# Layer norm, windowed attention and a gated product on eight cores: products of zeros ahead of the first transposes, one weight load issued later, ten buffers for stored blocks

## Chip, cores and metric

The kernel runs on the 8 cores of one Trainium2 chip. The metric is the device time in microseconds of the slowest core. A die has four cores (0 to 3 and 4 to 7). The cores share nothing but the chip: each has its own rows and loads all weights itself.

## What is computed

```
xn = layernorm(x)                                # x: [1, 8192, 2048] f32
q, k, v = xn @ Wq.T, xn @ Wk.T, xn @ Wv.T        # 16 heads of 128
scores = 30 * tanh(q k / sqrt(128) / 30)         # row i sees keys j with j <= i and i - j < 1024
s = (softmax(scores) @ v) @ Wo.T
bw = sign(W) * mean(|W|) of each output row      # W = ffn weight; sign is +1 at 0
g = silu(xn @ bw.T + bias)
y = x + s * g
```

## The kernel before, in words

Each core owns 1024 of the 8192 rows and also needs the 1024 rows ahead of them for keys and values, so it normalizes 2048 rows: 16 blocks of 128 rows, called x0 to x15 here. Weights are cast from f32 to bf16 by the transfer itself, issued on GpSimd's queue, into `wring`, five slots of 1 MB of source each (`load`, line 219). Blocks of x, stored blocks and most other transfers are issued on SyncE's queue.

**First stage.** SyncE issues the loads of x0 to x5 at once, 1 MB each (line 172); the load of x(t) for t of 6 and up waits until x(t-6) is normalized. VectorE takes the statistics of a block (lines 531 to 536), GpSimd the power and the normalized bf16 block `xn_tm` (lines 227 to 234), TensorE transposes it with 16 products against the identity (`x_transpose`, line 309), ScalarE copies the two halves to `xn_fm` (`x_evict`, line 463). GpSimd issues Wv of group 0 before all this (line 223), Wk after x1, Wq after x7. TensorE's first work is x0 and x1, then projection tiles T0 to T19 of group 0 with the transposes of one or two blocks behind each (`follow0`): T0 (values, 32 products with 256 columns), transposes of x2 and x3, T1 (values), x4, T2 (keys), x5, T3, x6, T4, x7, T5 and so on. T1 needs all four blocks x0 to x3 in `xn_fm`, T2 needs Wk.

**Middle.** Groups 1 to 7 (two heads each): 20 tiles a group, 8 of keys, 8 of values, 4 of queries, between them the scores of the group before (`scores`, line 347) and its products with the values (`values`, line 369). VectorE evicts the tiles and does masks and normalization (`masks` and `norm`, called by `attention` on VectorE), ScalarE tanh and exp. The order is written out by hand in each engine's program.

**Feed-forward stage.** Tiles T160 to T195: for each of four column blocks one tile with the row means of |W| (line 435, from `diag`, which VectorE fills in `diagonals`, line 552) and eight tiles with the signs of W (line 443).

**Output stage.** 32 tiles n = 0 to 31 (T196 on) of 16 products with 512 columns (line 456). VectorE multiplies a tile with the gate into `om` (line 667) and adds the block of x, `xr`, into `out_st` (line 672); SyncE stores `out_st` (line 211) and then issues the load of `xr` for tile n + 12 (line 203). Four buffers `out_st`, twelve of `xr`, two tiles of PSUM. GpSimd issues the five last loads of Wo beside it.

Lines that say how the stage ends on each engine:

```
            e.wait_ge(R["xr_ld"][n % NXR], 16 * (n // NXR + 1))
            if n >= 4:
                e.wait_ge(R["y_st"][n % 4], 16 * (n // 4))
```

Of the kernel before, what the change touches and what calls it, by code (L numbers as in the profile page):

```python
# [7 lines left out]
F32 = mybir.dt.float32  # L8
# [3 lines left out]
ALU = mybir.AluOpType  # L12
# [10 lines left out]
NXB = 6  # L23
NXT = 4
NW = 5
NXR = 12
VP = 130

SEMS = (
    "ident_ld", "const_ld", "half_set", "x_st", "x_mv", "x_rstd", "x_nmr", "xn_done", "xtr_mm", "xev",  # L30
    "ones_set", "proj_mm", "ev_act", "ev_dve", "s_mm", "tanh_done", "exp_done", "mask_done",
    "pv_mm", "rc_done", "norm_done", "o_tr", "abs_row", "abs_sum", "diag_set", "sgn_done", "bias_half", "u_done",
    "th_done", "z_done", "out_done", 
)
SEM_RINGS = {"x_ld": NXB, "w_ld": NW, "bias_ld": 4, "nat_ld": 1, "xr_ld": NXR, "y_st": 4}


def build_nc():
    nc = bass.Bass("TRN2", target_bir_lowering=False)

    xs = nc.dram_tensor("xs", [SLAB, D], F32, kind="ExternalInput").ap()
# [26 lines left out]
    stats = nc.alloc_sbuf_tensor("stats", [128, 2, 24], F32)  # L68
    mv = nc.alloc_sbuf_tensor("mv", [128, 16, 6], F32)
    nat = nc.alloc_sbuf_tensor("nat", [128, 1024], F32)  # L70
    mhalf = nc.alloc_sbuf_tensor("mhalf", [128, 1], F32)
    asum = nc.alloc_sbuf_tensor("asum", [128, 2, 16], F32)
    alpha_b = nc.alloc_sbuf_tensor("alpha_b", [128, 512], F32)
# [2 lines left out]
    def at(t):  # L76
        return nc.lookup_mloc(t).addr
# [7 lines left out]
    diag = nc.alloc_sbuf_tensor_at("diag", [128, 4, 128], F32, offset=at(k_fm[0]) + 6144)  # L85
    ubuf = nc.alloc_sbuf_tensor_at("ubuf", [128, 2, 512], F32, offset=at(v_aug[0]))
    tbuf = nc.alloc_sbuf_tensor_at("tbuf", [128, 2, 512], F32, offset=at(v_aug[0]) + 4096)

    xr = [nc.alloc_sbuf_tensor_at(f"xr{i}", [128, 512], F32,
                                  offset=at(k_fm[1]) + 2048 * i if i < 4 else at(ebuf) + 2048 * (i - 4))  # L90
          for i in range(NXR)]
    out_st = nc.alloc_sbuf_tensor_at("out_st", [128, 4, 512], F32, offset=at(v_aug[1]))
    om = nc.alloc_sbuf_tensor_at("om", [128, 2, 512], F32, offset=at(q_fm[1]))

    pr_ps = nc.alloc_psum_tensor("pr_ps", [128, 2, 512], F32)
# [37 lines left out]
    def w_v(g):  # L133
        return 3 * g + 1
# [33 lines left out]
    def prog_sync(e):  # L168
        for t in range(16):
            if t >= NXB:  # L170
                e.wait_ge(S["xn_done"], t - NXB + 1)
            e.dma_start(out=xbuf[t % NXB][:], in_=xs[x_row(t):x_row(t) + 128, :]).then_inc(R["x_ld"][t % NXB], 16)
        e.dma_start(out=bias0[:], in_=biasb[:, 0:512]).then_inc(R["bias_ld"][0], 16)
        def nat_load(k):

            if k >= 1:
                e.wait_ge(S["abs_row"], k)
            e.dma_start(out=nat[:], in_=wfr[(k // 2) * 128:(k // 2) * 128 + 128,
                                           (k % 2) * 1024:(k % 2) * 1024 + 1024]).then_inc(R["nat_ld"][0], 16)

        for U in range(32):
            if U < 28:

                k = 5 * (U // 4) + (0 if U % 4 == 0 else U % 4 + 1)
                if k < 32:
                    nat_load(k)
                if U % 4 == 0 and k + 1 < 32:
                    nat_load(k + 1)
            e.wait_ge(S["norm_done"], U + 1)
            if U >= 1:  # L190
                e.wait_ge(S["o_tr"], 16 * U)
            g, h, qB = U // 4, (U // 2) % 2, U % 2
            e.dma_start(out=o_fm[:, 2 * g + h, qB * 512:qB * 512 + 512].rearrange("p (j q) -> p j q", q=128),
                        in_=o_nm[:, U % 2].rearrange("p j d -> p (j d)"),
                        transpose=True).then_inc(S["o_tr"], 16)
            if U == 27:

                for ob in range(1, 4):
                    e.dma_start(out=bias_sb[:, ob - 1], in_=biasb[:, ob * 512:ob * 512 + 512]).then_inc(
                        R["bias_ld"][ob], 16)  # L200
        def xr_load(n):
            ob, tc = n // 8, n % 8
            e.dma_start(out=xr[n % NXR][:], in_=xs[1024 + tc * 128:1024 + tc * 128 + 128,
                                                   ob * 512:ob * 512 + 512]).then_inc(R["xr_ld"][n % NXR], 16)

        for n in range(NXR):
            xr_load(n)
        for n in range(32):
            ob, tc = n // 8, n % 8
            e.wait_ge(S["out_done"], n + 1)  # L210
            e.dma_start(out=y[tc * 128:tc * 128 + 128, ob * 512:ob * 512 + 512],
                        in_=out_st[:, n % 4]).then_inc(R["y_st"][n % 4], 16)
            if n + NXR < 32:
                xr_load(n + NXR)
        for i in range(4):
            e.wait_ge(R["y_st"][i], 16 * 8)

    def prog_gpsimd(e):
        def load(n, src):
            e.dma_start(out=w_tile(n), in_=src.rearrange("p a b -> p (a b)")).then_inc(R["w_ld"][n % NW], 16)  # L220

        e.memset(mhalf[:], -0.5).then_inc(S["half_set"], 1)
        load(w_v(0), wv[0])
        e.wait_ge(S["half_set"], 1)
        for t in range(16):
# [72 lines left out]
        load(w_o(3, 1), wo[3, :, 8:16])  # L298

    def prog_tensor(e):  # L300
        e.wait_ge(S["ident_ld"], 16)

        def bank_free(T):
# [86 lines left out]

        for t in range(2):
            x_transpose(t)
        for T in range(20):
            if T == 0:
                e.wait_ge(R["w_ld"][w_v(0) % NW], w_val(w_v(0)))
# [62 lines left out]
    def prog_scalar(e):  # L460
        e.dma_start(out=ident[:], in_=identh).then_inc(S["ident_ld"], 16)

        def x_evict(t):
            for half in range(2):
                e.wait_ge(S["xtr_mm"], 2 * t + half + 1)
                e.copy(xn_fm[:, 8 * half:8 * half + 8, x_row(t):x_row(t) + 128],  # L466
                       tp(t)[:, 1024 * half:1024 * half + 1024].rearrange("p (a b) -> p a b", b=128)).then_inc(
                    S["xev"], 1)
# [56 lines left out]
        gate(31)  # L525

    def prog_vector(e):
        for t in range(16):
            e.wait_ge(R["x_ld"][t % NXB], 16 * (t // NXB + 1))
            for c in range(4):  # L530
                m = e.bn_stats(stats[:, t % 2, 6 * c:6 * c + 6], xbuf[t % NXB][:, 512 * c:512 * c + 512])  # L531
            m.then_inc(S["x_st"], 1)
            e.wait_ge(S["x_st"], 2 * t + 1)
            e.bn_aggr(mv[:, t, 0:2], stats[:, t % 2]).then_inc(S["x_st"], 1)
            e.wait_ge(S["x_st"], 2 * t + 2)
            e.tensor_scalar(mv[:, t, 5:6], mv[:, t, 1:2], EPS, None, ALU.add).then_inc(S["x_mv"], 1)
# [59 lines left out]
        for g in range(1, NG):  # L596
            p = g % 2
            for t in range(20):
                T = 20 * g + t
                e.wait_ge(S["proj_mm"], T + 1)  # L600
                if t < 8:
                    oc, nb = t // 4, t % 4
                    m = e.tensor_copy(k_fm[p][:, oc, nb * 512:nb * 512 + 512], pr_ps[:, T % 2])  # L603
                elif t < 16:
                    j = t - 8
                    m = e.tensor_copy(v_aug[p][:, 2 * j:2 * j + 2, :, 0:128],  # L606
                                      pr_ps[:, T % 2].rearrange("p (c h d) -> p c h d", c=2, h=2))
                else:
                    oc, qb = (t - 16) // 2, (t - 16) % 2
                    m = e.tensor_copy(q_fm[p][:, oc, qb * 512:qb * 512 + 512], pr_ps[:, T % 2])  # L610
                m.then_inc(S["ev_dve"], 1)
                attention(g - 1, t)
                if t in (3, 6, 9, 13, 18):
                    k = 5 * (g - 1) + (3, 6, 9, 13, 18).index(t)
                    if k < 32:
                        abs_rows(k)
                if g == 7:
                    if t == 9:
                        e.wait_ge(S["abs_row"], 32)
                        e.tensor_tensor(asum[:, 0], asum[:, 0], asum[:, 1], ALU.add).then_inc(S["abs_sum"], 1)  # L620
                    elif t in (10, 11):
                        signs(0, t - 10)
                    elif t == 19:
                        e.wait_ge(S["abs_sum"], 1)

                        e.wait_ge(S["s_mm"], 18 * 7)
                        diagonals(0)

        def gate(n):
            e.wait_ge(S["th_done"], n + 1)  # L630
# [29 lines left out]
        for n in range(32):  # L660
            ob, tc = n // 8, n % 8
            T = T_out(n)
            e.wait_ge(S["proj_mm"], T + 1)
            e.wait_ge(S["z_done"], n + 1)
            if n >= 2:
                e.wait_ge(S["out_done"], n - 1)
            e.tensor_tensor(om[:, n % 2], pr_ps[:, T % 2], zview(tc, ob), ALU.mult).then_inc(S["ev_dve"], 1)  # L667
            e.wait_ge(R["xr_ld"][n % NXR], 16 * (n // NXR + 1))
            if n >= 4:
                e.wait_ge(R["y_st"][n % 4], 16 * (n // 4))  # L670
            e.wait_ge(S["ev_dve"], T - 19)
            e.tensor_tensor(out_st[:, n % 4], om[:, n % 2], xr[n % NXR][:], ALU.add).then_inc(S["out_done"], 1)  # L672

    with contextlib.ExitStack() as stack:
        S = {name: stack.enter_context(nc.semaphore(name)) for name in SEMS}
# [56 lines left out]
```

## Time and profile before

| | us |
|---|---|
| median of 3 runs | 969.45 |
| all three | 973.01, 969.42, 969.45 |
| the profiled execution, its own time | 974.33 |
| its span (slowest core, 5) | 972.8 |
| spans of the cores, 0 to 7 | 965.8, 971.9, 962.8, 971.9, 963.6, 972.8, 970.8, 964.7 |
| TensorE busy in the span of core 5 | 930.4 |

The span is the time from the first to the last instruction of a core; the execution's own time is 1.5 us longer. Busy time counts matmuls whose ends are modelled, so it is a measure of how seldom TensorE has nothing to do, not of its speed. PE is TensorE's matmul, PEld its weight load, DVE VectorE, ACT ScalarE, POOL GpSimd, SP SyncE; an SPq or POOLq in front of a transfer is the queue that issues it.

### The profile page before, as it was taken

What the parts mean: (1) busy time and instruction counts of PE and PEld (TensorE: products, weight loads), DVE (VectorE), ACT (ScalarE), POOL (GpSimd) and SP (SyncE); (2) the same over time, 40 slices, a digit from 0 to 9 for tenths busy, and PEclk for the clock granted to TensorE, in tenths of its full rate; (3) what the DMA queues carried; (4) which work ended last, traced back from release to release, by engine and by line L of the source; (5) the groups of instructions that cost most, each with busy time, mean ns of one, the idle gap of its engine ahead of it and who ended that gap; (6) DMA issues with size and microseconds to landing.
All of it is one profiled execution on the core that took longest, in us unless ns stands there. A gap on an engine that the chain in (4) does not pass through costs nothing.

```text
span 972.8 us, 16290 instructions; the slowest of 8 cores (962.8 to 972.8 us)
## 1 busy us (share of the span) xinstructions
PE 930.4 (96%) x6432; PEld 572.7 (59%) x6432; DVE 352.0 (36%) x749; ACT 355.0 (36%) x373; POOL 117.7 (12%) x129
## 2 busy tenths in 40 slices
PE   0799999999999999999999999999999999999898
PEld 0666548756854875685487558648745554444343
DVE  3662023223332322333232233323236555333343
ACT  1355154434435443443545344354436631100000
POOL 2673000000000000000000000000013434400000
PEclk9999999999999999999999999999999999999899
DMA  8997084343243435324443433333240536489941
GB/s 228 291 288 142 1 152 81 61 98 68 54 81 83 79 59 103 71 50 76 88 78 59 103 67 54 75 88 56 38 93 6 93 59 175 82 149 191 219 144 76
DMA packets 40522, 98.73 MB, mean 101 GB/s; under 512 B 20224, under 2 KB 20480, under 8 KB 33280
## 3 DMA queue, kind: packets, MB, share of 16 engines
q0 software_dynamic: 5760, 41.95, 27.0%
q1 hardware_dynamic: 34112, 55.59, 20.4%
q8 instruction: 52, 0.85, 0.4%
q10 hardware_dynamic: 576, 0.17, 0.1%
q14 instruction: 22, 0.18, 0.1%
HBM read 127.05 MB, written 8.39 MB: 139 GB/s over the span
## 4 chain that ended last, share of the span: by engine, by line
PE 91%; DMA 6%; DVE 1%; ACT 1%; issue 1%; POOL 0%; DVEq 0%; SPq 0%; ACTq 0%; POOLq 0%
PE pr_ps L333 23%; PE pr_ps L323 23%; PE pr_ps L342 11%; PE pr_ps L443 11%; PE pr_ps L456 7%; PE o_ps L377 7%; PE s_ps L362 5%; DMA y<-out_st 4%; DMA xbuf<-xs 2%; PE s_ps L315 1%; PE s_ps L365 1%; ACT xn_fm L466 1%; DVE om L667 0%; PE pr_ps L435 0%; DVE out_st L672 0%
## 5 line engine op out<-in xcount | busy, mean ns | idle before, releaser
L475 ACT ACTIVATE s_ps<-s_ps 128x1024 f32<-128x1024 f32 x144 | 145.4, 1010 | 348.9 <-PE s_ps L362 206.3
L333 PE MATMUL pr_ps<-wring,xn_fm 128*128 128x256 bf16 x2048 | 236.7, 275 | 5.9 <-ACT xn_fm L466 5.9
L323 PE MATMUL pr_ps<-xn_fm,wring 128*128 128x512 bf16 x1024 | 231.0, 379 | 0.0
L333 PEld LDWEIGHTS pr_ps<-wring,xn_fm 128*128 128x128 bf16 x2048 | 200.9, 99 | 37.5 <-issue 6.4
L323 PEld LDWEIGHTS pr_ps<-xn_fm,wring 128*128 128x128 bf16 x1024 | 99.2, 98 | 111.6
L481 ACT ACTIVATE ebuf<-s_ps 128x1024 bf16<-128x1024 f32 x144 | 147.6, 1025 | 21.2 <-ACT s_ps L475 0.8
L456 PE MATMUL pr_ps<-wring,o_fm 128*128 128x512 bf16 x512 | 113.4, 385 | 5.3 <-DVE om L667 5.2
L342 PE MATMUL pr_ps<-xn_fm,wring 128*128 128x512 bf16 x512 | 114.6, 379 | 0.0
L443 PE MATMUL pr_ps<-wring,xn_fm 128*128 128x512 bf16 x512 | 113.6, 379 | 0.1
L603 DVE CAST k_fm<-pr_ps 128x512 bf16<-128x512 f32 x56 | 38.7, 692 | 181.2 <-PE pr_ps L323 181.2
L606 DVE CAST v_aug<-pr_ps 128x512 bf16<-128x512 f32 x56 | 38.7, 692 | 145.3 <-PE pr_ps L333 145.3
L456 PEld LDWEIGHTS pr_ps<-wring,o_fm 128*128 128x128 bf16 x512 | 50.6, 99 | 67.9 <-issue 9.4
L443 PEld LDWEIGHTS pr_ps<-wring,xn_fm 128*128 128x128 bf16 x512 | 49.7, 98 | 58.1 <-issue 0.3
L342 PEld LDWEIGHTS pr_ps<-xn_fm,wring 128*128 128x128 bf16 x512 | 49.6, 98 | 57.8
L362 PE MATMUL s_ps<-q_fm,k_fm 128*128 128x512 bf16 (+3 forms) x288 | 80.7, 344 | 0.0
L377 PEld LDWEIGHTS o_ps<-v_aug,ebuf 128*128 128x128 bf16 x1152 | 67.9, 97 | 7.8 <-issue 1.5
L377 PE MATMUL o_ps<-v_aug,ebuf 128*128 128x129 bf16 x1152 | 70.6, 219 | 0.9 <-DVE ebuf L576 0.9
L531 DVE BATCH_NORM_STATS2 stats<-xbuf 128x6 f32<-128x512 f32 x64 | 39.6, 681 | 29.8 <-DMA xbuf<-xs 29.8
L610 DVE CAST q_fm<-pr_ps 128x512 bf16<-128x512 f32 x28 | 19.4, 692 | 67.0 <-PE pr_ps L342 67.0
L275 POOL TENSOR_TENSOR ubuf<-ubuf,bias_sb 128x512 f32<-128x512 f32 x24 | 36.3, 1512 | 56.7 <-DVE ubuf L653 54.8
L667 DVE TENSOR_TENSOR om<-pr_ps,xn_fm 128x512 f32<-128x512 f32 x32 | 22.1, 691 | 53.9 <-PE pr_ps L456 53.9
L315 PE MATMUL s_ps<-ident,xn_tm 128*128 128x128 bf16 x256 | 18.4, 230 | 23.7 <-POOL xn_tm L234 23.7
(44 smaller groups left out, 440.8 us busy)
## 6 DMA issues: line engine op xcount, KB each, us to landing
xbuf<-xs SPq DMA_DIRECT2D x16, 1024.0 KB, 18.3
nat<-wfr SPq DMA_DIRECT2D x32, 512.0 KB, 5.6
wring<-wv POOLq DMA_DIRECT2D x8, 1024.0 KB, 11.2
wring<-wk POOLq DMA_DIRECT2D x8, 1024.0 KB, 10.7
wring<-wq POOLq DMA_DIRECT2D x8, 1024.0 KB, 10.9
wring<-wf POOLq DMA_DIRECT2D x8, 1024.0 KB, 9.9
wring<-wo POOLq DMA_DIRECT2D x8, 1024.0 KB, 16.9
xr<-xs SPq DMA_DIRECT2D x32, 256.0 KB, 10.4
```

Of the source, the lines that this page charges most:

```text
L323: m = e.matmul(pr_ps[:, T % 2], w[:, dk, oc * 128:oc * 128 + 128], xn_fm[:, dk, nb * 512:nb * 512 + 512], start=(dk == 0), stop=(dk == 15))
L333: m = e.matmul(pr_ps[:, T % 2, c * 256:c * 256 + 256], xn_fm[:, dk, rows:rows + 128], w[:, dk], start=(dk == 0), stop=(dk == 15))
L342: m = e.matmul(pr_ps[:, T % 2], w[:, dk, oc * 128:oc * 128 + 128], xn_fm[:, dk, 1024 + nb * 512:1024 + nb * 512 + 512], start=(dk == 0), s ...
L362: m = e.matmul(bank[:, 0:cut], k_fm[p][:, h, (kc + s) * 128:(kc + s + 1) * 128], q_fm[p][:, h, q0:q0 + cut], start=True, stop=True)
L377: m = e.matmul(o_ps[:, j, 0:129], ebuf[:, 9 * qB + slot_of(c), j * 128:j * 128 + 128], v_aug[p][:, 4 * qB + c, h, 0:129], start=(c == j), ...
L443: m = e.matmul(pr_ps[:, T % 2], xn_fm[:, dk, 1024 + tc * 128:1024 + tc * 128 + 128], w_half(w_f(ob, dk // 8))[:, dk % 8], start=(dk == 0), ...
L456: m = e.matmul(pr_ps[:, T % 2], o_fm[:, dk, tc * 128:tc * 128 + 128], w_half(w_o(ob, dk // 8))[:, dk % 8], start=(dk == 0), stop=(dk == 15))
L475: e.activation(s_ps[:, b:b + 2], s_ps[:, b:b + 2], AF.Tanh, scale=float(SCALE / CAP)).then_inc(S["tanh_done"], 1)
L481: e.activation(ebuf[:, 2 * k:2 * k + 2], s_ps[:, b:b + 2], AF.Exp, scale=float(CAP)).then_inc(S["exp_done"], 1)
L531: m = e.bn_stats(stats[:, t % 2, 6 * c:6 * c + 6], xbuf[t % NXB][:, 512 * c:512 * c + 512])
L603: m = e.tensor_copy(k_fm[p][:, oc, nb * 512:nb * 512 + 512], pr_ps[:, T % 2])
L606: m = e.tensor_copy(v_aug[p][:, 2 * j:2 * j + 2, :, 0:128], pr_ps[:, T % 2].rearrange("p (c h d) -> p c h d", c=2, h=2))
```

## The change

It does six things. VectorE first sets 512 columns of `q_fm[0]` to zero, and TensorE multiplies them with themselves: 40 products with 512 columns before x0, 16 between x0 and x1, 4 behind x1, all into `o_ps`, which nothing reads before it is written again. ScalarE copies one column of the zeros first. GpSimd issues Wv of group 0 only when x0 has landed. VectorE fills `diag` for the first column block one step earlier, at t = 18 of group 7, ahead of the masks of that step. `out_st` has ten buffers, in memory that is free by then. `xr` has eight, so the load behind store n is that of tile n + 8.

```diff
-NXR = 12
+NXR = 8
+NY = 10
...
-SEM_RINGS = {"x_ld": NXB, "w_ld": NW, "bias_ld": 4, "nat_ld": 1, "xr_ld": NXR, "y_st": 4}
+SEM_RINGS = {"x_ld": NXB, "w_ld": NW, "bias_ld": 4, "nat_ld": 1, "xr_ld": NXR, "y_st": NY}
...
+    warm = nc.alloc_sbuf_tensor("warm", [128, 1], F32)
...
-    xr = [nc.alloc_sbuf_tensor_at(f"xr{i}", [128, 512], F32,
-                                  offset=at(k_fm[1]) + 2048 * i if i < 4 else at(ebuf) + 2048 * (i - 4))
-          for i in range(NXR)]
-    out_st = nc.alloc_sbuf_tensor_at("out_st", [128, 4, 512], F32, offset=at(v_aug[1]))
+    xr = nc.alloc_sbuf_tensor_at("xr", [128, NXR, 512], F32, offset=at(ebuf))
+    y_at = ([at(v_aug[1]) + 2048 * i for i in range(4)] + [at(k_fm[1]) + 2048 * i for i in range(4)]
+            + [at(q_fm[0]) + 2048 * i for i in range(2)])
+    out_st = [nc.alloc_sbuf_tensor_at(f"out_st{i}", [128, 512], F32, offset=y_at[i]) for i in range(NY)]
...
             e.dma_start(out=y[tc * 128:tc * 128 + 128, ob * 512:ob * 512 + 512],
-                        in_=out_st[:, n % 4]).then_inc(R["y_st"][n % 4], 16)
+                        in_=out_st[n % NY][:]).then_inc(R["y_st"][n % NY], 16)
             if n + NXR < 32:
                 xr_load(n + NXR)
-        for i in range(4):
-            e.wait_ge(R["y_st"][i], 16 * 8)
+        for i in range(NY):
+            e.wait_ge(R["y_st"][i], 16 * ((32 - i + NY - 1) // NY))
...
         e.memset(mhalf[:], -0.5).then_inc(S["half_set"], 1)
+
+        e.wait_ge(R["x_ld"][0], 16)
         load(w_v(0), wv[0])
...
     def prog_tensor(e):
+
+        idle = q_fm[0][:, 0, 0:512]
+        e.wait_ge(S["idle_set"], 1)
+
+        def idle_run(n):
+            for _ in range(n):
+                e.matmul(o_ps[:, 0:2].rearrange("p a b -> p (a b)"), idle[:, 0:128], idle, start=True, stop=True)
+
+        idle_run(40)
         e.wait_ge(S["ident_ld"], 16)
...
-        for t in range(2):
-            x_transpose(t)
+        x_transpose(0)
+        idle_run(16)
+        x_transpose(1)
+        idle_run(4)
...
         e.dma_start(out=ident[:], in_=identh).then_inc(S["ident_ld"], 16)
+        e.wait_ge(S["idle_set"], 1)
+        e.copy(warm[:], q_fm[0][:, 0, 0:1]).then_inc(S["act_set"], 1)
...
     def prog_vector(e):
+        e.memset(q_fm[0][:, 0, 0:512], 0.0).then_inc(S["idle_set"], 1)
...
                 m.then_inc(S["ev_dve"], 1)
+                if g == 7 and t == 18:
+                    e.wait_ge(S["abs_sum"], 1)
+
+                    e.wait_ge(S["s_mm"], 18 * 7)
+                    diagonals(0)
                 attention(g - 1, t)
...
-                    elif t == 19:
-                        e.wait_ge(S["abs_sum"], 1)
-
-                        e.wait_ge(S["s_mm"], 18 * 7)
-                        diagonals(0)
...
-            if n >= 4:
-                e.wait_ge(R["y_st"][n % 4], 16 * (n // 4))
+            if n >= NY:
+                e.wait_ge(R["y_st"][n % NY], 16 * (n // NY))
             e.wait_ge(S["ev_dve"], T - 19)
-            e.tensor_tensor(out_st[:, n % 4], om[:, n % 2], xr[n % NXR][:], ALU.add).then_inc(S["out_done"], 1)
+            e.tensor_tensor(out_st[n % NY][:], om[:, n % 2], xr[:, n % NXR], ALU.add).then_inc(S["out_done"], 1)
```

## Rows read from the trace of the kernel before

**Rows 1.** The page: its first line, and the chain that ended last by engine.

```profile
span 972.8 us, 16290 instructions; the slowest of 8 cores (962.8 to 972.8 us)
...
PE 91%; DMA 6%; DVE 1%; ACT 1%; issue 1%; POOL 0%; DVEq 0%; SPq 0%; ACTq 0%; POOLq 0%
```

**Rows 2.** Timeline of TensorE, first stage, core 5 (start, length, [idle before <- releaser]).

```profile
28.76 6.50 PE L333 MATMUL pr_ps<-wring,xn_fm 128*128 128x256 bf16 x32 [1.31 <-ACT xn_fm L466]
...
39.75 3.65 PE L333 MATMUL pr_ps<-wring,xn_fm 128*128 128x256 bf16 x32 [2.70 <-ACT xn_fm L466]
43.24 1.06 PE L315 MATMUL s_ps<-ident,xn_tm 128*128 128x128 bf16 x16
...
59.25 3.65 PE L333 MATMUL pr_ps<-wring,xn_fm 128*128 128x256 bf16 x32 [1.87 <-ACT xn_fm L466]
```

**Rows 3.** Timeline of TensorE, core 3: T1, T5, line 435, the output stage.

```profile
39.06 5.32 PE L333 MATMUL pr_ps<-wring,xn_fm 128*128 128x256 bf16 x32 [2.70 <-ACT xn_fm L466]
...
60.23 3.65 PE L333 MATMUL pr_ps<-wring,xn_fm 128*128 128x256 bf16 x32 [1.87 <-ACT xn_fm L466]
...
719.09 1.79 PE L435 MATMUL pr_ps<-diag,meanm 128*128 128x128 f32 x8 [2.01 <-DVE diag L554]
...
852.05 51.96 PE L456 MATMUL pr_ps<-wring,o_fm 128*128 128x512 bf16 x240
907.27 60.46 PE L456 MATMUL pr_ps<-wring,o_fm 128*128 128x512 bf16 x272 [3.25 <-DVE om L667]
```

**Rows 4.** Timeline of VectorE, core 5: statistics of x0, x1 and x3.

```profile
9.83 2.48 DVE L531 BATCH_NORM_STATS2 stats<-xbuf 128x6 f32<-128x512 f32 x4 [9.83 <-DMA xbuf<-xs]
18.99 2.47 DVE L531 BATCH_NORM_STATS2 stats<-xbuf 128x6 f32<-128x512 f32 x4 [6.06 <-DMA xbuf<-xs]
...
25.71 2.47 DVE L531 BATCH_NORM_STATS2 stats<-xbuf 128x6 f32<-128x512 f32 x4 [0.57 <-DMA xbuf<-xs]
```

**Rows 5.** Timeline of GpSimd, core 5: x0 normalized, and the issue of Wk.

```profile
14.27 2.05 POOL L234 TENSOR_SCALAR xn_tm<-xbuf,mv 128x2048 bf16<-128x2048 f32 x1 [0.18 <-POOL mv L229]
...
25.38 0.61 POOL L220 DMA_DIRECT2D wring<-wk  x1
```

**Rows 6.** Transfer queues of core 5 in 30 to 35 us (packets, MB, share of 16 engines).

```profile
q0 software_dynamic: 66, 0.54, 66.9%
q1 hardware_dynamic: 71, 0.52, 31.7%
```

**Rows 7.** The same in 20 to 25 us, when no weights move.

```profile
q1 hardware_dynamic: 240, 1.72, 102.9%
```

**Rows 8.** Timeline of TensorE, core 2: T5 and the output stage.

```profile
57.71 3.65 PE L333 MATMUL pr_ps<-wring,xn_fm 128*128 128x256 bf16 x32 [1.87 <-ACT xn_fm L466]
...
847.89 110.67 PE L456 MATMUL pr_ps<-wring,o_fm 128*128 128x512 bf16 x512
```

**Rows 9.** Timeline of core 5 around the end of group 7, TensorE and VectorE.

```profile
711.85 0.63 DVE L576 TENSOR_TENSOR ebuf<-ebuf,tri 128x128 bf16<-128x128 bf16 x4
...
713.89 2.21 PE L377 MATMUL o_ps<-v_aug,ebuf 128*128 128x129 bf16 x36
...
717.10 0.87 DVE L554 TENSOR_SCALAR diag<-ident,asum 128x128 f32<-128x128 bf16 x4
```

**Rows 10.** Timelines of VectorE and TensorE, core 5, output stage.

```profile
902.08 0.69 DVE L672 TENSOR_TENSOR out_st<-om,xr 128x512 f32<-128x512 f32 x1 [9.78 <-DMA y<-out_st]
...
849.58 48.69 PE L456 MATMUL pr_ps<-wring,o_fm 128*128 128x512 bf16 x224
903.52 64.74 PE L456 MATMUL pr_ps<-wring,o_fm 128*128 128x512 bf16 x288 [5.25 <-DVE om L667]
```

**Rows 11.** Loads of xr on core 5, 840 to 973 us: issue to landing.

```profile
DMA to landing us min/median/max: 4.4/10.9/23.7
```

**Rows 12.** Stores of y on core 5 in the same stretch.

```profile
DMA to landing us min/median/max: 2.4/5.8/22.6
```

**Rows 13.** Windows of core 5: 0 to 50 us (busy and count by engine, granted clock, transfers).

```profile
0.00:50.00 50.00, 22.27 (x184) 16.87 (x185) 24.73 (x52) 13.97 (x16) 22.23 (x30) 1.00 0.95 261
```

More of the change, by code:

```diff
@@ L25 @@
 NW = 5
-NXR = 12
+NXR = 8
+NY = 10
 VP = 130
 SEMS = (
-    "ident_ld", "const_ld", "half_set", "x_st", "x_mv", "x_rstd", "x_nmr", "xn_done", "xtr_mm", "xev",
+    "ident_ld", "const_ld", "half_set", "idle_set", "act_set", "x_st", "x_mv", "x_rstd", "x_nmr", "xn_done", "xtr_mm", "xev",
     "ones_set", "proj_mm", "ev_act", "ev_dve", "s_mm", "tanh_done", "exp_done", "mask_done",
@@ L202, in xr_load @@
             ob, tc = n // 8, n % 8
-            e.dma_start(out=xr[n % NXR][:], in_=xs[1024 + tc * 128:1024 + tc * 128 + 128,
+            e.dma_start(out=xr[:, n % NXR], in_=xs[1024 + tc * 128:1024 + tc * 128 + 128,
                                                    ob * 512:ob * 512 + 512]).then_inc(R["xr_ld"][n % NXR], 16)
```

## The prediction

> **What bounds the kernel now.** I read the page first: the chain that ended last is TensorE for 91%, transfers for 6% of the 972.8 us [rows 1]. So only idle time of TensorE, or time at its lower clock, can be won. The list of cores comes second (its spans are in the table above): core 2 needs 962.8 us, core 3 971.9 and core 5 972.8 for the same work. The TensorE timelines of these cores say where they part. Between T5 and the output stage core 2 takes 847.89 - 57.71 = 790.18 us, and its 512 output products run without a gap in 110.67 us, 216 ns each; 4.2 us later its span ends [rows 1, 8]. Nothing there can move but what is named below. Four places are left.
>
> Start: TensorE waits for rows. T0, 32 products, takes 6.50 us, T1, the same work, 3.65 [rows 2], and T1 5.32 on core 3 [rows 3]. A product with 256 columns thus costs 203 or 114 ns, so TensorE starts at the lower of its two levels, 1.2 instead of 2.4 GHz, and on five of eight cores (0, 1, 3, 4, 6) it falls back in the 2.70 us ahead of T1. The window view gives a granted clock of 1.00 for the first 50 us of core 5 [rows 13]; the durations contradict it, and I go by them. The Trainium skill ("TensorE: Matmul & The Clock Gate", What's actually happening) says that the throttled state is the default and that activity releases it; by the granted clock alone the zeros would bring nothing.
>
> Group 7 to feed-forward: 2.01 us idle for `diag` on every core, and on core 3 the clock drops there: line 435 takes 1.79 us, and T5 to output takes 852.05 - 60.23 = 791.82 us, 1.64 more than on core 2 [rows 3, 8].
>
> Output stage: on core 5 an add waits 9.78 us for a store out of one of four buffers; TensorE is idle for 5.25 us and comes back at the lower clock: 288 products in 64.74 us are 2.5 us over 216 ns each [rows 10]. Core 3 idles 3.25 us [rows 3]; core 2 not at all.
>
> **The change, part by part.**
>
> *Ten store buffers.* The longest store takes 22.6 us [rows 12]. Buffer n is asked for again ten tiles later, 10 x 3.46 = 34.6 us (a tile is 110.67/32, [rows 8]), instead of 13.8. The waits go. Core 5 gets 903.52 + 64.74 - 849.58 - 110.67 = 8.0 us back, core 3 907.27 + 60.46 - 852.05 - 110.67 = 5.0 [rows 3, 8, 10]. What is late next is `xr`: with eight buffers a load is issued eight tiles, 27.6 us, ahead of its add, less 1.2 us for the add and the store's issue: 26.4 us. The longest load takes 23.7 us [rows 11], so 0 us, with 2.7 us to spare and about 3 us more in the second PSUM tile. Bounds: 0 to 5 us. SyncE's ten last waits instead of four: all but the last are for stores long landed, 0 to 0.3 us, taken as 0.
>
> *diag one step earlier.* Its 0.87 us now stand before the masks, which end at 712.48 while the products that use them start at 713.89 [rows 9]: 0.5 us are left, so no cost. TensorE gets 2.01 us on every core, and cores such as 3 the 1.64 us of clock [rows 3]. Next late would be the tile itself: nothing. Bounds: 1.5 to 2.0, and 0 to 1.7.
>
> *Wv behind x0.* Weights and rows share the engines: beside a casting load x moves 0.52 MB and weights 0.54 MB in 5 us [rows 6], alone x moves 1.72 MB [rows 7]. x0 is used at 9.83 and x1 only at 18.99 [rows 4]. Without Wv I let x run at 0.34 MB/us until Wv's packets come, some 4 us after its issue (Wk, issued at 25.38, is seen in none before 29 us; [rows 5] has the issue). Then x0 lands at about 7.3 (bounds 6.5 and 9.0) and Wv starts at 11.5. By then x has 2.7 MB: x1 at 10 to 11, x2 at 16. From there x gets 0.108 MB/us: x3 at 26, Wv at 22, and Wk, which GpSimd now issues behind x1 at about 17.5, keeps weights flowing until 33: x4 at 34.5, x5 at 37.5. x3 thus comes when it does now, 25.71 [rows 4]: the load is moved, not saved. The Trainium skill ("DMA: Bandwidth & Descriptors", Issuing engines are not separate DMA queues) has all queues interleave on the same 16 engines; that is the second rival. From landing to normalized takes 14.27 + 2.05 - 9.83 = 6.5 us [rows 4, 5]. GpSimd's wait delays only Wv: its next work needs x0 too, and the issue (0.6 us, [rows 5]) lies inside the 3.3 us that VectorE needs first. SyncE's loads are not behind it.
>
> *Zeros.* 40 products are 8.6 us at 216 ns, 17.3 at double; T0 stayed low for some 27 of its products, 5.7 us ((6.50 - 3.65)/0.107, [rows 2]). I take 3 to 6 us low, so they end at 11 to 13, before x0 is normalized at about 13.8. Sixteen more take 3.5 us and end at 18, when x1 is ready; four more end at 20, beside the copies that take 1.31 us ahead of T0 [rows 2]. They delay little: 0 to 0.5 us. The clock is then high, but T0 waits for Wv until about 22, and the clock may fall again. T0 ends at 26 to 28 instead of 35.3.
>
> *What that is worth.* x3 is normalized at 32.5; 1 to 1.9 us of transposes and 1.3 of copies put T1 at 35 to 36, after an idle 5 us, so likely low: 5.3 to 6.5 us, T1's end at 41 to 42. x4, normalized at 41.0, asks for the same. Now the transposes of x4 start at 43.24 and T5 16.0 us later [rows 2]. So T5 starts at 57.0 to 58.2; for the slowest core I take 58.0 instead of 59.25 (core 5) or 60.23 (core 3). So most of a gain of 8 us at x1 is given back at x3 and x4. Bounds: 55.5 (x4 early, clock high) and 61.
>
> ScalarE's copy only moves its table load forward: 0, hidden before x0; without that cover 1.3 us. VectorE's memset: before x0, 0.
>
> *The sum* for the slowest core: 58.0 + 790.2 - 2.0 + 110.7 + 4.3 = 961.2 us of span (4.3: 4.2 on core 2, 4.5 on core 5, last product to end, [rows 1, 8, 10]). The profiled execution took 974.33 for 972.8, 1.5 over: 962.7 us, against 974.33. That execution is 4.9 over the median of 969.45; the stall at the stores varies. Core 3 without it would end at 852.05 + 110.7 + 4.2 = 967.0, with 1.5 968.5, near the lowest run. So against the median 1 us comes from the buffers, 3.6 from `diag`, 2.2 from the start.
>
> **The rivals.**
>
> *The start is better than I think* (0.10). If Wv lands by 20 and TensorE keeps its clock through both gaps, T5 starts at 55.5 to 56.5: 960 to 961 us. For it: cores 2, 5 and 7 keep the clock over 2.70 us. Against: x4.
>
> *The start gains nothing* (0.18). The bytes ahead of x4 are the same, both weights now come before it, and a low T1 (2.85 us more) eats the rest: T5 at 60 to 61, 964.7 to 965.7 us. By the Trainium skill's rule on the shared engines, taken alone, this is the case. For it: the shared engines [rows 6]. If zeros didn't raise the clock (the change not doing what it says), the result is the same within 1 us, as T0 is not what T1 waits for.
>
> *xr comes late* (0.08). Stores no longer pause, so some three more tiles (1.5 MB at 0.34 MB/us, 4.5 us) queue behind the weights: a load of 23.7 us becomes 28, VectorE waits 1.8, TensorE perhaps 0 to 2 and then the clock: 964 to 968 us.
>
> *Slower* (0.04). The same place, tiles 16 to 24: eight `xr` buffers instead of twelve. Each microsecond of a load over 26.4 + 3 = 29.4 us is one of TensorE, plus 2.5 for the clock. At 39 us it is 962.7 + 9.6 + 2.5 = 974.8. It decides from a load of 39 us, or two of 34. Against: no load took over 23.7 [rows 11], the weights' bytes are the same.
>
> **How the numbers follow.** Forecast 0.60, and the four above. A measurement of this kernel can tell about 0.5%, 4.85 us: faster is under 964.6, slower over 974.3. Faster: 0.60 + 0.10 and 0.06 of the edges of the second and third rival, 0.76; slower 0.04; same 0.20. The range runs from 959.5 (T5 at 55, less than the first rival's best) to 967.0, which takes in the second rival and most of the third.
>
> **What would show it.** Right: no wait at line 672 for a store, 512 output products in 111 us on all cores, line 435 without idle time, x1 used before 13, T0 at 22 and waiting for Wv, T1 waiting for x3's copies at 35 to 36, T5 at 57 to 58. Wrong: waits at line 672 for `xr`; T5 later than 60; products of zeros at over 400 ns throughout; a new idle time at the masks of group 6.

## The result and the profile after

The changed kernel takes 963.76 us (median of 4, 963.08 to 964.56). The kernel before took 970.98 beside it (median of 4, 969.42 to 973.01); the ratio is 0.9916, 95% interval 0.9898 to 0.9933. The profiled execution took 963.08 us with a span of 961.5. The forecast was 962.7 and 961.2. Some executions of the kernels below were disturbed and took 3 to 20% longer; every median, range and number of runs leaves them out.

The first question is whether the gain lies where the sum put it. The list of cores (span, mean granted clock) answers for the spread: the slowest and the fastest core are 2.2 us apart, before it was 10.0.

```profile
core 0: 960.7 us, clock 0.996
core 1: 959.3 us, clock 0.993
core 2: 959.9 us, clock 0.994
core 3: 961.0 us, clock 0.997
core 4: 960.4 us, clock 0.996
core 5: 960.5 us, clock 0.996
core 6: 961.5 us, clock 0.994
core 7: 960.4 us, clock 0.995
```

TensorE's timeline on core 6, the slowest, in the first stage (start, length, [idle before <- releaser]) answers to [rows 2, 3, 8]:

```profile
14.51 1.05 PE L327 MATMUL s_ps<-ident,xn_tm 128*128 128x128 bf16 x16 [1.01 <-POOL xn_tm L237]
15.61 3.40 PE L310 MATMUL o_ps<-q_fm 128*128 128x512 bf16 x15
18.85 1.06 PE L327 MATMUL s_ps<-ident,xn_tm 128*128 128x128 bf16 x16
19.74 1.03 PE L310 MATMUL o_ps<-q_fm 128*128 128x512 bf16 x4
23.97 5.32 PE L345 MATMUL pr_ps<-wring,xn_fm 128*128 128x256 bf16 x32 [3.20 <-DMA wring<-wv]
29.12 1.06 PE L327 MATMUL s_ps<-ident,xn_tm 128*128 128x128 bf16 x16
33.07 1.05 PE L327 MATMUL s_ps<-ident,xn_tm 128*128 128x128 bf16 x16 [2.89 <-POOL xn_tm L237]
35.84 6.53 PE L345 MATMUL pr_ps<-wring,xn_fm 128*128 128x256 bf16 x32 [1.72 <-ACT xn_fm L483]
42.21 1.06 PE L327 MATMUL s_ps<-ident,xn_tm 128*128 128x128 bf16 x16
...
58.22 3.65 PE L345 MATMUL pr_ps<-wring,xn_fm 128*128 128x256 bf16 x32 [1.87 <-ACT xn_fm L483]
```

The transposes of x0 and x1 run at 2.4 GHz on this core (1.05 us; 1.86 without the zeros, in e3 below). On cores 1 and 7, which idle 3.26 and 3.02 us between the 40 products and x0, those of x0 take 1.87 and 1.74 us. Then TensorE waits 3.20 us for Wv, falls back, and T0 takes 5.32 us; it waits 2.89 us for x3 and 1.72 for its copies, and T1 takes 6.53. The transposes of x4 follow at 42.21 without a wait, so on this core the slow T1 sets T5, which starts at 58.22; on cores 0, 3, 4, 5 and 7 TensorE waits 0.3 to 1.6 us for x4 there. The five rows of VectorE say why (x0, x1, x2, x3, x4 are used here), against [rows 4]:

```profile
7.86 2.47 DVE L549 BATCH_NORM_STATS2 stats<-xbuf 128x6 f32<-128x512 f32 x4 [6.14 <-DMA xbuf<-xs]
11.25 2.47 DVE L549 BATCH_NORM_STATS2 stats<-xbuf 128x6 f32<-128x512 f32 x4 [0.29 <-DMA xbuf<-xs]
16.61 2.47 DVE L549 BATCH_NORM_STATS2 stats<-xbuf 128x6 f32<-128x512 f32 x4 [2.26 <-DMA xbuf<-xs]
26.36 2.47 DVE L549 BATCH_NORM_STATS2 stats<-xbuf 128x6 f32<-128x512 f32 x4 [6.65 <-DMA xbuf<-xs]
34.03 2.47 DVE L549 BATCH_NORM_STATS2 stats<-xbuf 128x6 f32<-128x512 f32 x4 [4.57 <-DMA xbuf<-xs]
```

Against the same core before (18.90, 26.02 and 29.07), x1 comes 7.7 us earlier, x3 0.3 later and x4 5.0 later. Between them weights and rows share the engines, as the queues of core 6 show for 20 to 25 us (packets, MB, share of 16 engines):

```profile
q0 software_dynamic: 84, 0.56, 67.9%
q1 hardware_dynamic: 85, 0.57, 34.6%
```

The end of group 7 on core 6, VectorE's timeline, against [rows 9]: `diag` first, then the masks.

```profile
709.67 0.69 DVE L628 CAST q_fm<-pr_ps 128x512 bf16<-128x512 f32 x1 [3.19 <-PE pr_ps L354]
710.28 0.87 DVE L572 TENSOR_SCALAR diag<-ident,asum 128x128 f32<-128x128 bf16 x4
711.06 0.63 DVE L589 TENSOR_TENSOR ebuf<-ebuf,tri 128x128 bf16<-128x128 bf16 x4
711.60 0.63 DVE L594 TENSOR_TENSOR ebuf<-ebuf,tri 128x128 bf16<-128x128 bf16 x4
```

And TensorE from there on, against [rows 3, 10]: no idle time ahead of the row means (line 449 now), none in the output stage.

```profile
714.90 1.11 PE L449 MATMUL pr_ps<-diag,meanm 128*128 128x128 f32 x8
...
846.20 110.67 PE L470 MATMUL pr_ps<-wring,o_fm 128*128 128x512 bf16 x501
```

From T5 to the output stage it is 846.20 - 58.22 = 787.98 us; the sum had 788.2. The view shows 501 of the 512 output products, since some records are missing; their time is that of core 2 before. No core has a wait for `xr` or a store in this stage; the longest load of `xr` on any core takes 22.1 us, the longest store 20.8, both on core 5.

### The profile page after: what moved, and what is told of

It is laid out like the page before. It is cut to its first block, busy times and chain, and to the rows that moved or that the text cites. A ratio compares the mean times of both kernels' runs of the same rounds, so it can differ in the third digit from the quotient of the medians.

```text
span 961.5 us, 16307 instructions; the slowest of 8 cores (959.3 to 961.5 us)
## 1 busy us (share of the span) xinstructions
PE 937.8 (98%) x6384; PEld 577.9 (60%) x6492; DVE 352.6 (37%) x750; ACT 355.0 (37%) x374; POOL 117.7 (12%) x129
## 4 chain that ended last, share of the span: by engine, by line
PE 94%; DMA 2%; issue 1%; DVE 1%; ACT 1%; POOL 0%; SPq 0%; DVEq 0%; ACTq 0%; POOLq 0%
PE pr_ps L345 23%; PE pr_ps L335 23%; PE pr_ps L354 11%; PE pr_ps L470 11%; PE pr_ps L457 11%; PE o_ps L389 7%; PE s_ps L374 5%; DMA xbuf<-xs 2%; PE s_ps L377 1%; PE s_ps L327 1%; ACT xn_fm L483 0%; PE pr_ps L449 0%; DVE stats L549 0%; POOL xn_tm L237 0%; DVE om L685 0%
## 5 line engine op out<-in xcount | busy, mean ns | idle before, releaser
L335 PE MATMUL pr_ps<-xn_fm,wring 128*128 128x512 bf16 x992 | 227.5, 379 | 1.7
L354 PE MATMUL pr_ps<-xn_fm,wring 128*128 128x512 bf16 x496 | 113.4, 379 | 0.8
L470 PE MATMUL pr_ps<-wring,o_fm 128*128 128x512 bf16 x501 | 110.1, 379 | 0.6
L354 PEld LDWEIGHTS pr_ps<-xn_fm,wring 128*128 128x128 bf16 x512 | 49.6, 98 | 57.8
L374 PE MATMUL s_ps<-q_fm,k_fm 128*128 128x512 bf16 (+3 forms) x254 | 72.9, 339 | 1.4
L685 DVE TENSOR_TENSOR om<-pr_ps,xn_fm 128x512 f32<-128x512 f32 x32 | 22.1, 692 | 60.5 <-PE pr_ps L470 60.5
L671 DVE TENSOR_TENSOR ubuf<-pr_ps,alpha_b 128x512 f32<-128x512 f32 x32 | 22.1, 691 | 51.9 <-PE pr_ps L457 51.6
```

The lines of the kernel that those rows point to most:

```text
L335: m = e.matmul(pr_ps[:, T % 2], w[:, dk, oc * 128:oc * 128 + 128], xn_fm[:, dk, nb * 512:nb * 512 + 512], start=(dk == 0), stop=(dk == 15))
L354: m = e.matmul(pr_ps[:, T % 2], w[:, dk, oc * 128:oc * 128 + 128], xn_fm[:, dk, 1024 + nb * 512:1024 + nb * 512 + 512], start=(dk == 0), s ...
L374: m = e.matmul(bank[:, 0:cut], k_fm[p][:, h, (kc + s) * 128:(kc + s + 1) * 128], q_fm[p][:, h, q0:q0 + cut], start=True, stop=True)
L470: m = e.matmul(pr_ps[:, T % 2], o_fm[:, dk, tc * 128:tc * 128 + 128], w_half(w_o(ob, dk // 8))[:, dk % 8], start=(dk == 0), stop=(dk == 15))
```

## The experiments

All are written against the changed kernel unless said otherwise. They ran in three batches on three chips, e1 to e4, e5 to e8, e9 and e10; the medians of before beside them were 972.52, 972.63 and 972.66 us, so times are compared directly too.

**e1: the buffers alone.**

```diff
         e.memset(mhalf[:], -0.5).then_inc(S["half_set"], 1)
-        e.wait_ge(R["x_ld"][0], 16)
         load(w_v(0), wv[0])
...
-        idle_run(40)
...
-        idle_run(16)
...
-        idle_run(4)
...
-                if g == 7 and t == 18:
-                    e.wait_ge(S["abs_sum"], 1)
-                    e.wait_ge(S["s_mm"], 18 * 7)
-                    diagonals(0)
...
+                    elif t == 19:
+                        e.wait_ge(S["abs_sum"], 1)
+                        e.wait_ge(S["s_mm"], 18 * 7)
+                        diagonals(0)
```

> Only the ten store buffers with eight xr buffers; no products of zeros, Wv issued at once, diag at its old place (the memset of zeros and ScalarE's one-column copy stay). My theory (stores stalled TensorE in the output stage only, everything ahead of it unchanged): no wait for a store at the add, 512 output products in about 111 us on every core; T5 starts at 57.5 to 60.3 us, 2.0 us idle for diag; slowest span 965.5 to 967.0, time 967.0 to 968.5, some 2.5 to 4 us under the median of before. Rival one (the buffers are the whole gain): 963.8. Rival two (xr loads come late with eight buffers): waits at the add for xr, time 969 or more.

969.06 us (5 runs, 968.46 to 969.19), ratio 0.9956, 0.9942 to 0.9970. That is 3.5 us under before, and 0.6 over the upper end of my forecast. No wait for a store or for `xr`, and 110.67 us for the output products on every core. The slowest core is 6 with 967.6 us, 2.4 us over the next, core 7. Its T5 starts 1.2 us later (60.01 against 58.77), and it loses 1.8 us here (TensorE), which my sum had left out; core 7's end behind the last product is 0.7 longer:

```profile
718.87 1.60 PE L445 MATMUL pr_ps<-diag,meanm 128*128 128x128 f32 x8 [2.01 <-DVE diag L568]
721.55 4.01 PE L453 MATMUL pr_ps<-wring,xn_fm 128*128 128x512 bf16 x15 [0.22 <-issue]
725.83 3.62 PE L453 MATMUL pr_ps<-wring,xn_fm 128*128 128x512 bf16 x16
```

It is [rows 3] again: after 2.01 us of idle time the eight products take 1.60 instead of 1.13 us and the first tile 4.01 instead of 3.62. From T5 to the output stage it is 792.00 us, on the cores that keep their clock 790.2 to 790.3. The other seven cores keep their clock over the same gap.

**e2: diag alone,** in the kernel before.

```diff
+                if g == 7 and t == 18:
+                    e.wait_ge(S["abs_sum"], 1)
+                    e.wait_ge(S["s_mm"], 18 * 7)
+                    diagonals(0)
                 attention(g - 1, t)
...
-                    elif t == 19:
-                        e.wait_ge(S["abs_sum"], 1)
-                        e.wait_ge(S["s_mm"], 18 * 7)
-                        diagonals(0)
```

> The kernel before with diag filled at t = 18 of group 7, ahead of the masks, and nothing else. My theory: the 2.01 us idle ahead of line 435 is gone on all cores, with it the drop of the clock there on the cores that had it (1.64 us on core 3); T5 to the first output product takes about 788.2 us instead of 790.2 or 791.8. The stalls at the stores stay, at other lengths: time 966.5 to 969.5. Rival (the masks come 0.87 us later and the products with the values of group 6 wait for them, or the next wait is only moved): idle time of 0.4 to 1 us ahead of the last values of group 6, and a gain under 1 us in that stretch.

970.14 us (8 runs, 968.04 to 972.46), ratio 0.9972, 0.9956 to 0.9989. The idle time is gone on all cores, and line 435 takes 1.11 us on each. T5 to output is 788.0 to 788.1 us on seven cores; on core 6 it is 789.63, as the clock falls in the 1.96 us ahead of T5, which takes 5.32 instead of 3.65. The time is 0.6 us above the upper end of the forecast; the stalls at the stores stay. TensorE of core 5, the slowest (968.8 us), idles here and comes back at the lower clock:

```profile
900.00 64.63 PE L456 MATMUL pr_ps<-wring,o_fm 128*128 128x512 bf16 x288 [4.34 <-DVE om L667]
```

Alone, `diag` gains 972.52 - 970.14 = 2.4 us.

**e3: no products of zeros.**

```diff
-        idle_run(40)
...
-        idle_run(16)
...
-        idle_run(4)
```

> The changed kernel without its 60 products of zeros (the memset, the wait for it and ScalarE's copy stay). My theory (T1 and x4 wait for rows, T0 isn't what counts, and the clock falls again while TensorE waits for Wv and x3): x0 and x1 transposed at 1.2 GHz, T0 at 5.3 to 6.5 us, T1 still starts at 34 to 37.5, T5 at 56 to 59; time 963.3 to 965.5, within 1.5 us of the changed kernel. Rival (the zeros bring the gain at the start): T5 at 59 to 61, time 966 to 967.

963.80 us (4 runs, 963.39 to 964.43), ratio 0.9902, 0.9883 to 0.9920: the same as the changed kernel. TensorE on core 6:

```profile
15.10 1.86 PE L326 MATMUL s_ps<-ident,xn_tm 128*128 128x128 bf16 x16 [15.10 <-POOL xn_tm L237]
19.04 1.87 PE L326 MATMUL s_ps<-ident,xn_tm 128*128 128x128 bf16 x16 [2.07 <-POOL xn_tm L237]
25.13 5.78 PE L344 MATMUL pr_ps<-wring,xn_fm 128*128 128x256 bf16 x32 [4.23 <-DMA wring<-wv]
```

The transposes pay 0.8 us each and nobody waits for them: T0 waits for Wv until 24.4 to 25.3 without zeros, 24.0 to 26.1 with them. T5 starts at 56.2 to 59.6 over the cores (56.1 to 58.2 with zeros).

**e4: Wv issued at once.**

```diff
         e.memset(mhalf[:], -0.5).then_inc(S["half_set"], 1)
-        e.wait_ge(R["x_ld"][0], 16)
         load(w_v(0), wv[0])
```

> The changed kernel with Wv issued at the start, as before. My theory (order of bytes): x1 used at 17 to 19 us instead of 11, Wk behind it; T0 at 27 to 29, at either clock; T1 at 36 to 39; T5 at 57.5 to 60; time 964.3 to 966.5, some 1 to 2 us over the changed kernel. Rival one (moving Wv gains nothing, since x4 waits for the same bytes, and the zeros are the gain): T5 as in the changed kernel, 56 to 58.2, time 963.8. Rival two (Wv's move is worth more than the sum says): T5 at 60 to 61, time 967.

963.73 us (4 runs, 963.57 to 963.92), ratio 0.9902, 0.9887 to 0.9918. Rival one, and half of my theory fell: T0 and T1 come where I put them (27.4 to 29.3 and 35.7 to 38.0), T5 at 55.3 to 58.9, but the time isn't 1 to 2 us longer. T0 takes 3.65 to 4.67 us here, 4.98 to 6.43 in e1, which has no zeros: the four products behind x1 lie right ahead of T0 now. The rows are there early in this order (x4 is used at 27.5 to 29.1), so T1 waits for what follows T0, and a shorter T0 brings it forward.

**e5: neither zeros nor Wv's wait;** the two edits of e3 and e4 together.

> The changed kernel without products of zeros and with Wv issued at once: ten buffers and diag one step earlier are left (memset, its wait and ScalarE's copy stay). Zeros alone and Wv alone measured as much as both. My theory now (each of the two wins the same 1 to 2 us at T5, since both end at the same wait for rows): T5 at 60.0 to 60.3 on the slowest core, time 60.2 + 788.2 + 110.7 + 4.3 + 1.5 = 964.9 us, 964.5 to 965.5. Rival (the start is worth nothing, diag and buffers are everything): 963.8, with T5 of the slowest core under 59.

964.94 us (4 runs, 964.88 to 965.40), ratio 0.9920, 0.9906 to 0.9934; T5 of the slowest core at 60.12. As forecast. So either part of the start is worth 1.2 us, and both together the same 1.2. T5 starts at 57.8 to 60.1 over the cores and at 57.7 to 60.2 before: the memset and ScalarE's copy, which every variant of the changed kernel keeps, gain nothing that shows there. Against e1, `diag` is worth 969.06 - 964.94 = 4.1 us. On core 6, the slowest in e1 and level with core 3 here, T5 to output takes 787.99 instead of 792.00 us: 2.2 for the wait, 1.8 for the clock. In e2 it was worth 2.4, since the stalls at the stores still decided there which core ends last; what a part is worth depends on what has been taken away before it.

**e6: Wk issued behind x2.** Both parts end in waits for bytes that Wk holds back, so its place was tried next.

```diff
-            if t == 1:
+            if t == 2:
                 load(w_k(0), wk[0])
```

> The changed kernel with Wk issued when x2 is normalized instead of x1. Theory (order of bytes: Wk now runs ahead of x3 and x4 and holds them back): x3 used at about 23.5 to 25 us instead of 24.2 to 27.6, x4 at 27 to 29 instead of 33.2 to 35, T1 at 33 to 35, Wk landed at 37 to 39, T5 at 54.9 to 57, where x6, used at 41 in every version, is the bound; time 961.5 to 963.3. Rival one (TensorE then waits for Wk ahead of T2): a wait for wring<-wk of 1 to 4 us and 964 to 966. Rival two (x4 isn't what counts): T5 and time as in the changed kernel, 963.8.

962.95 us (4 runs, 962.78 to 963.29), ratio 0.9899, 0.9883 to 0.9915. x4 is used at 28.3 to 31.6 us instead of 33.2 to 35.0, T2 never waits for Wk, but T1 starts no earlier (34.9 to 38.2): T0, at 24.3 to 27.4, waits for Wv and then runs at the lower clock for most of its length (5.10 to 6.57 us). T5 starts at 55.9 to 58.2, up to 1.2 us later than forecast. Core 3, the slowest:

```profile
27.36 5.15 PE L345 MATMUL pr_ps<-wring,xn_fm 128*128 128x256 bf16 x32 [2.79 <-DMA wring<-wv]
37.00 5.32 PE L345 MATMUL pr_ps<-wring,xn_fm 128*128 128x256 bf16 x32 [2.70 <-ACT xn_fm L483]
...
58.20 3.65 PE L345 MATMUL pr_ps<-wring,xn_fm 128*128 128x256 bf16 x32 [1.90 <-ACT xn_fm L483]
```

**e7: e6 with zeros in the waits for Wv and x3.**

```diff
-        idle_run(4)
+        idle_run(16)
...
             for t in follow0(T):
                 x_transpose(t)
+                if T == 0:
+                    idle_run(8 if t == 2 else 6)
```

> As the one before, and with more products of zeros: 16 instead of 4 behind x1, 8 between the transposes of x2 and x3, 6 behind x3. Theory (the clock falls in the waits for Wv and x3, and T0 and T1 pay for it): T0 and T1 at 3.65 us on nearly all cores, T5 at 54.9 to 56, time 961 to 962.3. Rival (x6 or Wk is the bound, or the products delay the real ones): no gain over the one before, T1 warm but followed by a longer wait.

962.21 us (4 runs: 961.88, 962.02, 962.41, 963.96), ratio 0.9895, 0.9881 to 0.9909. T0 and T1 take 3.65 us on all eight cores and T5 starts at 55.2 to 57.0. On core 2, the slowest, TensorE still waits 1.37 us for x3 and 1.28 for x5:

```profile
25.60 3.65 PE L345 MATMUL pr_ps<-wring,xn_fm 128*128 128x256 bf16 x32
...
33.24 1.05 PE L327 MATMUL s_ps<-ident,xn_tm 128*128 128x128 bf16 x16 [1.37 <-POOL xn_tm L237]
...
36.01 3.65 PE L345 MATMUL pr_ps<-wring,xn_fm 128*128 128x256 bf16 x32 [0.42 <-ACT xn_fm L485]
...
45.29 1.05 PE L327 MATMUL s_ps<-ident,xn_tm 128*128 128x128 bf16 x16 [1.28 <-POOL xn_tm L237]
```

**e8: six buffers of xr.**

```diff
-NXR = 8
+NXR = 6
```

> The changed kernel with six xr buffers instead of eight, the rest as it is. A load of xr is then issued 6 x 3.46 - 1.2 = 19.5 us ahead of its add; the longest took 18 to 22 us in the changed kernel. Theory: one or two waits for xr of up to 2.5 us on some cores, mostly absorbed by the second PSUM tile; time 963.8 to 965. Rival (the ring could be cut freely): no wait, 963.8. Rival two (a loss of clock follows): 966 or more.

963.65 us (4 runs, 963.33 to 964.14), ratio 0.9906, 0.9892 to 0.9920: the changed kernel's time. The adds do wait for `xr` on seven of eight cores, at most 2.2 us (core 4), yet TensorE's output stage is 110.67 us long on all of them: which fits the slack that the sum put into the second PSUM tile. Waits of VectorE on core 0 (us in total, times, longest):

```profile
DVE out_st L690 <- DMA xr<-xs: 2.8, 2, 1.8
```

**e9: four store buffers.**

```diff
-NY = 10
+NY = 4
```

> The changed kernel with four store buffers instead of ten, eight xr buffers kept. Theory (the four buffers were the stall, and the start's gain doesn't take it away): adds wait for stores up to 5 to 10 us on some cores, TensorE idles 0.3 to 5 us there and comes back at 1.2 GHz on some; slowest span 961.5 plus 2 to 8, time 965 to 971, and more spread from run to run than the changed kernel's 1.5 us. Rival (with the rest of the change the stage would have been free of stalls anyway): 963.8.

968.25 us (9 runs, 965.22 to 971.86), ratio 0.9965, 0.9943 to 0.9986: 4.5 us over the changed kernel. On core 6 an add waits 10.95 us for a store, TensorE idles 6.42 and 288 products take 64.04 us, 1.8 over 216 ns each:

```profile
899.02 0.69 DVE L690 TENSOR_TENSOR out_st<-om,xr 128x512 f32<-128x512 f32 x1 [10.95 <-DMA y<-out_st]
...
900.46 64.04 PE L470 MATMUL pr_ps<-wring,o_fm 128*128 128x512 bf16 x288 [6.42 <-DVE om L685]
```

TensorE of four of the eight cores has no or hardly any stall (0 to 1.3 us), and they end at 959.9 to 962.4 us: the time is set by the worst of eight.

**e10: Wv at once, and zeros in every wait.**

```diff
-        e.wait_ge(R["x_ld"][0], 16)
...
-        idle_run(16)
+        idle_run(36)
...
             for t in follow0(T):
                 x_transpose(t)
+                if t == 3:
+                    idle_run(10)
```

> The changed kernel with Wv issued at once, 36 products of zeros between x0 and x1 instead of 16, and 10 behind the transposes of x3. Theory (with the clock held through every wait the order of Wv is worth nothing): T0 at 27 to 29 us and 3.65 us long on all cores, T1 8.9 us behind it and 3.65 us long, T5 at 55.4 to 57.2, time 961.8 to 962.7, as with Wk behind x2 and more zeros (962.2). Rival (Wv's place is worth its own 1 us): T5 at 57 to 58.5, time 963.2 to 964.5.

962.00 us (4 runs, 961.73 to 962.74), ratio 0.9900, 0.9874 to 0.9927. T0 and T1 take 3.65 us on all cores, T5 starts at 54.8 to 56.8. On core 0:

```profile
16.22 9.62 PE L309 MATMUL o_ps<-q_fm 128*128 128x512 bf16 x36
...
28.45 3.65 PE L344 MATMUL pr_ps<-wring,xn_fm 128*128 128x256 bf16 x32 [0.85 <-ACT xn_fm L484]
...
36.59 3.65 PE L344 MATMUL pr_ps<-wring,xn_fm 128*128 128x256 bf16 x32 [0.50 <-ACT xn_fm L484]
```

So e7 and e10 are 0.2 us apart, with Wv late and Wk behind x2, and with Wv first and Wk behind x1. They beat the changed kernel (963.76, and 963.65 for e8, beside e7) by 1.4 to 1.8 us, though one run of e7 lies among its runs. The changed kernel's own order with zeros in every wait was not run.

## Why the prediction was right, and where it wasn't

*The sum.* 58.0 + 790.2 - 2.0 + 110.7 + 4.3 stands against 58.22 + 787.98 + 110.67 and 961.5 - 846.20 - 110.67 = 4.6 us on the slowest core. The median is 1.1 us over the forecast; the profiled execution, 963.08, is 0.4 over, and it is the shortest of the four. The end, 4.3 said, is 4.6 us as the median of the eight cores; with four buffers it is 4.2, in e9 as before. SyncE's six further waits, put at nothing, may be these 0.4 us; no run separates them from the last store.

*The shares* were mis-sized, the buffers' most. Against the median of 969.45 I gave 1 us to the buffers, since that median is close to a kernel without stalls (968.5). e1 is such a kernel and takes 969.06, so the absolute step was right within 0.6 us; but the later medians of before are 972.5 to 972.7, and the buffers are worth 972.52 - 969.06 = 3.5 us of them, or 968.25 - 963.76 = 4.5 in e9. `diag` with its clock was put at 3.6 and measures 4.1. The start was put at 2.2 and measures 964.94 - 963.76 = 1.2. In the profiled executions it is 1.9 (T5 of the slowest core at 60.12 in e5 and 58.22 here, times of 964.98 and 963.08), but the other three runs of the changed kernel are up to 1.5 us longer than the profiled one. In this order the shares add up to 8.8 us against 972.5, where the forecast had 6.8 against 969.45: the time came out near because the sum was built from stages of the slowest core, not because the gain over the median was right.

*Ten buffers, eight of xr.* Right: no wait, the longest load 22.1 us against 26.4 of lead. e8 fits the slack of the second PSUM tile as well: leads of 19.5 us give waits of up to 2.2 us, but no lost time.

*diag.* Right, and the 0.5 us left ahead of the masks' products sufficed: no idle time there on any core.

*Wv behind x0.* Mostly right: x0 used at 7.8 to 9.1 us (7.3 said), x1 at 11.1 to 12.5, x3 at 24.2 to 27.6 (26), x4 at 33.2 to 35.0 (34.5). Too early was Wv: 22 said, awaited until 24.0 to 26.1, as on core 6 it takes 15.6 us from its issue (8.38) until T0 can start (23.97), more than the four of delay and ten of transfer that I had put. That T5 was still near was partly luck: on five cores TensorE waits another 1.0 to 2.9 us for x3 behind the late T0, so the delay costs nothing there; on cores 1 and 5 it doesn't wait for x3, and T1 starts when what follows T0 is done. The gain at x1 is given back at Wv, x3 and x4. The Trainium skill ("DMA: Bandwidth & Descriptors", Issuing engines are not separate DMA queues) has transfers of all issuing engines interleave on the same 16 DMA engines; the trace agrees (0.56 MB of weights beside 0.57 MB of rows in 5 us). Moving a load then changes the order of the bytes and not their number, and e7 and e10, with the clock held in two different orders, end 0.2 us apart. The rival that the start gains nothing gave 964.7 to 965.7; the time that it describes is that of e5, 964.94, which has neither part of the start.

*Zeros.* They ended at 12.0 to 13.5 us (11 to 13 said). Right that they are not what counts beside a late Wv (e3), and that the clock falls again in the waits that follow. What I hadn't seen is that T1 does wait for T0 when Wv comes first, so that either part alone wins the same 1.2 us (e3, e4, e5), and that the lower clock is most of what is left: e6 brings the bytes earlier and gains 0.8 us and e7 0.7 more with zeros where TensorE waits, but e10 gains 1.7 over e4 with zeros alone, the bytes as they were. How each part wins can be read: Wv late starts T0 earlier (24.4 to 25.3 us in e3, 27.4 to 28.9 in e5), zeros with Wv first shorten it (3.65 to 4.67 us in e4, 4.92 to 6.44 in e5). Why the two end at the same time is not settled; runs of one kernel are 0.3 to 1.5 us apart, and the T5 of the slowest core in one profile (58.9, 59.6 and 58.2) doesn't order them.

## What to carry to other kernels

Sum a span for the slowest core from its stages and compare that, not a median of three runs: where a stall comes and goes by core, the median of before is the least certain number. Work that only keeps the clock has to lie in the waits just ahead of the work that would pay for it; ahead of work that nobody waits for it gains nothing. What one part of a change is worth depends on which other parts are in place: `diag` gave 2.4 us beside the stalls and 4.1 without them. A load that is moved behind another must be followed until the last transfer that it shares the engines with.

## What the runs showed of the hardware

Weights and rows alternate by packet, whatever these carry. In 20 to 25 us of core 6, queue q0 (weights) and q1 (rows) moved 84 and 85 packets and 0.56 and 0.57 MB. In the output stage, where a row of a store or of `xr` is 2 KB, core 6 shows for 885 to 890 us:

```profile
q0 software_dynamic: 97, 0.70, 92.8%
q1 hardware_dynamic: 99, 0.17, 11.9%
```

Equal packets again, but a fourth of the bytes: stores crawl while weights flow. The two stores and two `xr` loads issued in these 5 us take 15.3 and 15.4 us to land (medians); in 920 to 950 us, when q0 moves nothing, it is 2.2 and 4.2. The Trainium skill ("DMA: Bandwidth & Descriptors", Queues, rings and completion order) has each engine take turns between queues by packets; the trace agrees.

A gap of 2.01 us lowered the clock on one core of eight in e1 and on cores 1 and 3 before; one of 1.96 us ahead of T5 lowered it on core 6 of e2 and not on core 0. Gaps of 2.70 ahead of T1 lowered it on five of eight before, so the same program gets either level. At the very start of the changed kernel the windows view gives core 6 a granted clock of 1.00 for 1.87 to 5.00 us, yet only eight of the 40 products begin there, some 0.43 us apart, where 216 ns is the spacing at 2.4 GHz: these begin at 1.2 GHz. The view shows the later drops (0.90 over 0 to 50 us), not the level that TensorE starts with.
